# Mixture of depths as one loop over attention units, four sets of two batches, with its weights loaded a stage earlier

## The diff under test

`mixture_of_depths` is written anew. Four sets of two batches take the place of two sets of four; a product has 256 columns. All attention units (32) run in one loop of 42 steps, and `beside(i)` says which other products stand in a step: turning the rows ("X"), projections ("Q", "V") of a set two sets ahead, output products ("O"), the second turn ("T"), hidden products ("H"), the feed-forward's output ("F"), putting back ("B"). Only sets 0 and 1 are projected ahead of the loop. The stacks of two sets stand beside each other; a stack's row in DRAM is now a piece of 8 heads by 256 tokens of bf16 (4 KB), because the columns of W_qkv are reordered on the host; key stacks of set 0 are issued by ScalarE's queue. PSUM has two own banks for the hidden products, and one each for turned probabilities and attention outputs. The block's weights are allocated ahead of the cross attention and loaded in its third batch.

```diff
 # cross_attention
                 for b in range(B):
+                    if routed and b == 2:
+                        for dst, src in router.loads():
+                            sp.dma_start(dst, src).then_inc(depths_loaded, 16)
...
+                    if routed and b == 3:
+                        pool.wait_ge(depths_loaded, 16 * len(router.loads()))
+                        pool.tensor_scalar(router.wqkv[:, :, 0:D], router.wqkv[:, :, 0:D], HD ** -0.5, None, ALU.mult).then_inc(depths_scaled, 1)
 # mixture_of_depths
-    SB = 2
+    SB = 4
     BS = B // SB
+    T = P * BS
...
+        START = [("X", 0), ("Q", 0, 0), ("Q", 0, 1), ("V", 0), ("X", 1), ("Q", 1, 0), ("Q", 1, 1), ("V", 1)]
+        def beside(i):
+            work = []
+            for s in range(2, SB):
+                work += {SETU * (s - 2) + 1: [("X", s)], SETU * (s - 2) + 2: [("Q", s, 0)], SETU * (s - 2) + 3: [("Q", s, 1)],
+                         SETU * (s - 2) + 4: [("V", s)]}.get(i, [])
+            for q in range(B):
+                j = q // BS
+                ff_at = SETU * j + (15, 16)[q % BS]
+                work += {NG * q + 7: [("O", q)], ff_at: [("F", q)], ff_at + 1: [("B", q)]}.get(i, [])
+            for j in range(SB):
+                work += {SETU * j + 13: [("T", j)], SETU * j + 14: [("H", j)]}.get(i, [])
+            return work
+        STEPS = SETU * (SB - 1) + 18
...
+        def stack_rows(s, h, which):
+            stk, item = ((q_stack, 2 * h), (k_stack, 2 * h + 1))[which]
+            for r, count in ((0, 3), (3, 2), (5, 1)):
+                dst = stk[HD * r:HD * (r + count), s % 2, 8 * h:8 * h + 8, :].rearrange("r h t -> r (h t)")
+                if which == 0:
+                    yield dst, scratch[s % 2, item, 0:count].rearrange("c (d h) t -> (c d) (h t)", h=8)
+                else:
+                    yield dst, scratch[s % 2, item, 3 - count].rearrange("(d h) t -> d (h t)", h=8).unsqueeze(0).to_broadcast([count, HD, 8 * T])
 # sync
-                    for half in range(2):
-                        for stk, item, which in ((q_stack, 2 * half, Q_PART), (k_stack, 2 * half + 1, K_PART)):
-                            for r, part in enumerate(which):
-                                sp.dma_start(stk[HD * r:HD * r + HD, 8 * half:8 * half + 8, :],
-                                             scratch[item, :, part, :].rearrange("(h d) t -> d h t", d=HD)).then_inc(stacked, 16)
+                    for h in range(2):
+                        sp.wait_ge(part2_cut, 2 * s + h + 1)
+                        wait(sp, stacked[s % 2][h], 96 * (s // 2))
+                        for item in (2 * h, 2 * h + 1):
+                            sp.dma_start(scratch[s % 2, item].rearrange("c p t -> p c t"), parts[:, item]).then_inc(parts_stored[h], 16)
+                        sp.wait_ge(parts_stored[h], 32 * s + 32)
+                        wait(sp, score_full, SETU * (s - 1))
+                        for which in range(1 if s == 0 else 2):
+                            for dst, src in stack_rows(s, h, which):
+                                sp.dma_start(dst, src).then_inc(stacked[s % 2][h], 16)
 # scalar, ahead of the loop
+                features(0)
+                for h in range(2):
+                    first_part(0, h)
+                    second_part(0, h)
+                features(1)
+                stack_keys(0)
+                stack_keys(1)
+                for h in range(2):
+                    first_part(1, h)
+                    second_part(1, h)
 # tensor
-                project(0)
-                pe.wait_ge(rest_loaded, 16 * (3 + FT))
-                attend(0)
-                project(1)
-                feed_forward(0)
-                attend(1)
-                feed_forward(1)
+                for what, *of in START:
+                    WORK[what](*of)
                 pe.wait_ge(constants, 1 + GH)
+                for i in range(STEPS):
+                    if i < UNITS:
+                        scores(i)
+                    if 0 <= i - 2 < UNITS:
+                        turn_probs(i - 2)
+                    if 0 <= i - 3 < UNITS:
+                        with_values(i - 3)
+                    for what, *of in beside(i):
+                        WORK[what](*of)
```

More of the change, by code:

```diff
@@ L1512, in mixture_of_depths, with sb, ps @@
     with ExitStack() as ctx:
[L1513 to L1523, removed]
+        def sb(what, shape, dt=F32):
+            return ctx.enter_context(nc.sbuf_tensor(f"depths_{what}", shape, dt))
+        def ps(what, shape, dt=F32):
+            return ctx.enter_context(nc.psum_tensor(f"depths_{what}", shape, dt))
         delta = sb("delta", [P, B, D])
         r_rms = sb("r_rms", [P, 2, B])
[L1527 to L1536, removed]
+        rows_a, rows_b = sb("rows_a", [P, BS, D]), sb("rows_b", [P, BS, D])
+        xT_a, xT_b = sb("xT_a", [P, KD, T]), sb("xT_b", [P, KD, T])
+        parts = sb("parts", [P, 4, 3, T], BF16)
+        rest = sb("rest", [P, 2, 2, T])
+        q_stack, k_stack = sb("q_stack", [P, 2, H, T], BF16), sb("k_stack", [P, 2, H, T], BF16)
+        values = sb("values", [P, 3, BS, H, 32])
         causal4 = sb("causal4", [P, GH, P], BF16)
@@ L1549, in mixture_of_depths @@
[L1549 to L1556, removed]
+        turned_ps = ps("turned_ps", [P, S])
@@ new lines, in mixture_of_depths @@
+        out_ps = ps("out_ps", [P, S])
+        constants, ms_eps, rms_done = sem("constants"), sem("ms_eps"), sem("rms_done")
+        a_rows, a_turned, a_copied, qk_full, v_full, v_copied = (
+            sem(s) for s in ("a_rows", "a_turned", "a_copied", "qk_full", "v_full", "v_copied"))
+        part0_cut, rest_done, part1_cut, part2_cut = (sem(s) for s in ("part0_cut", "rest_done", "part1_cut", "part2_cut"))
+        parts_stored = [sem(f"parts_stored{h}") for h in range(2)]
+        stacked = [[sem(f"stacked{i}{h}") for h in range(2)] for i in range(2)]
@@ new lines, in mixture_of_depths @@
+        STEPS = SETU * (SB - 1) + 18
+        assert all(not beside(i) for i in (STEPS, STEPS + 1, STEPS + 2, STEPS + 3))
+        uses = []
+        for what, *of in START + [w for i in range(STEPS) for w in beside(i)]:
+            if what == "B":
+                uses += [("B", of[0], h) for h in range(2)]
+            elif what != "H":
+                uses.append((what, *of))
+        place = {use: m for m, use in enumerate(uses)}
+        assert len(place) == len(uses)
+        def bank(*use):
+            return general[:, place[use] % 2]
@@ L1644, in _ @@
-                attend(1)
-                pool.wait_ge(sq_done, 2 * BS)
-                r_rms_of(1, BS, BS, 3)
+                for s in range(2):
+                    for h in range(2):
+                        third_part(s, h)
+                for i in range(STEPS):
+                    if 0 <= i - 1 < UNITS:
+                        scale(i - 1)
+                    for what, *of in beside(i - 1):
+                        if what == "Q":
+                            third_part(*of)
+                        if what == "O" and of[0] % BS == BS - 1:
+                            j = of[0] // BS
+                            pool.wait_ge(sq_done, BS * j + BS)
+                            r_rms_of(1, BS * j, BS, 2 + j)
@@ new lines, in first_part, with second_part, exponentials @@
+                def first_part(s, h):
+                    act.wait_ge(qk_full, 2 * s + h + 1)
+                    wait(act, parts_stored[h], 32 * s)
+                    act.activation(parts[:, 2 * h:2 * h + 2, 0], halves(bank("Q", s, h)), ACT.Copy).then_inc(part0_cut, 1)
+                def second_part(s, h):
+                    act.wait_ge(rest_done, 2 * s + h + 1)
+                    act.activation(parts[:, 2 * h:2 * h + 2, 1], rest[:, h], ACT.Copy).then_inc(part1_cut, 1)
+                def exponentials(n):
+                    act.wait_ge(max_done, n + 1)
+                    wait(act, turned, n - 2)
+                    for g in range(GH):
+                        act.activation(probs[:, n % 3, g], score_ps[:, n % 2, P * g:P * g + P], ACT.Exp, bias=neg_max[:, n % 4, g:g + 1],
+                                       accum_out=sums[:, n % 4, g:g + 1]).then_inc(exp_done, 1)
@@ L1695, in feed_forward, with features2, gates @@
+                def features2(j):
+                    act.wait_ge(b_turned, j + 1)
+                    wait(act, hidden_full, FT * j)
+                    for k in range(KD):
+                        act.activation(xT_b[:, k], bank("T", j)[:, T * k:T * k + T], ACT.Copy, scale=gains[:, 1, k:k + 1]).then_inc(b_copied, 1)
+                def gates(j):
                     for f in range(FT):
-                        n = FT * s + f
+                        n, r = FT * j + f, rows_of(f)
                         act.wait_ge(hidden_full, n + 1)
@@ new lines, in _ @@
+                for h in range(2):
[4 more added lines that the diff above has]
+                stack_keys(1)
+                for h in range(2):
```

(181 more changed lines are left out.)

339 lines of the change are left out of this document (112 added, 227 removed).

## The computation

```python
def _L0_ffn_ref(x, w_router, W_qkv, W_out, g1, g2, W1, W2, W3):
    # H = 16 heads of HD = 16, CAP = 128 tokens of each batch, DFF = 682
    scores = x @ w_router
    _, idx = jax.lax.top_k(scores, CAP)
    x_sel = jnp.take_along_axis(x, idx[:, :, None], axis=1)
    h = rmsnorm(x_sel, g1)
    qkv = (h @ W_qkv.T).reshape(Bq, CAP, 3, H, HD)
    q, k, v = jnp.moveaxis(qkv, 2, 0)
    att = jnp.einsum('bqhd,bkhd->bhqk', q, k) / math.sqrt(HD)
    att = jnp.where(mask, -jnp.inf, att)          # causal among the chosen
    att = jax.nn.softmax(att, axis=-1)
    o = jnp.einsum('bhqk,bkhd->bqhd', att, v).reshape(Bq, CAP, Dq)
    x_attn = o @ W_out.T
    h2 = rmsnorm(x_sel + x_attn, g2)
    x_ff = jax.nn.silu(h2 @ W1.T) * (h2 @ W2.T) @ W3.T
    x_proc = x_sel + x_attn + x_ff
    return x.at[jnp.arange(Bq)[:, None], idx].set(x_proc)
...
x = x + _L0_ffn_ref(_layernorm(x, axis=-1), ...)
```

## Baseline

| what | value |
|---|---|
| time, median of 3 runs | 2638.91 us (2628.2 to 2640.23) |
| the profiled execution | 2641.58 us, span 2639.9 us |
| PE busy over the span | 2316.5 us (88%) |
| DVE, ACT, POOL busy | 1453.2, 1130.4, 730.5 us |
| mean granted PE clock | 0.932 |
| mixture of depths in the trace | from about 830.5 to 1086.5 us |
| PE busy in that stretch | 184.86 of 256 us, granted clock 0.86 |

### Profiler output for the unedited kernel

The page is one execution under the profiler, slowest core; times in us unless marked ns, Lnnn a source line. Parts: engine busy times, 40 slices in busy tenths (PEclk is TensorE's granted clock), DMA queues, the critical chain, the costliest instruction groups (busy, mean ns, idle before and its releaser), DMA issues. The chain is left out here.

```text
span 2639.9 us, 44230 instructions
## 1 busy us (share of the span) xinstructions
PE 2316.5 (88%) x13938; PEld 1441.3 (55%) x13939; DVE 1453.2 (55%) x3873; ACT 1130.4 (43%) x2659; POOL 730.5 (28%) x844
## 2 busy tenths in 40 slices
PE   5999999889984487789999999878898599999998
PEld 2455555445553344423333443345557399999997
DVE  4776766338763324477777767354444834333433
ACT  1665666423331324247777776522232033333332
POOL 3121111144322202232222222053321333333333
PEclk8999999899996799889999999888896799999999
DMA  5233222100002440222222222100007412222221
GB/s 152 86 91 93 74 86 86 35 5 5 5 1 73 52 72 1 48 79 68 68 71 64 66 68 73 37 8 9 6 4 259 145 33 34 36 34 35 35 35 25
DMA packets 134895, 148.76 MB, mean 56 GB/s; under 512 B 25374, under 2 KB 119240, under 8 KB 134600
## 3 DMA queue, kind: packets, MB, share of 16 engines
q1 hardware_dynamic: 119080, 127.23, 16.7%
q0 software_dynamic: 13680, 17.84, 4.2%
q10 hardware_dynamic: 1968, 1.60, 0.5%
HBM read 100.71 MB, written 46.01 MB: 56 GB/s over the span
## 5 line engine op out<-in xcount | busy, mean ns | idle before, releaser
L446 ACT ACTIVATE self_probs<-self_score_ps 128x512 f32<-128x512 f32 (+3 forms) x1024 | 481.1, 516 | 316.1 <-PE self_score_ps L807 163.6
L612 DVE TENSOR_REDUCE self_neg_max<-self_max_ps 128x1 f32<-128x512 f32 x512 | 328.9, 685 | 147.3 <-PE self_max_ps L793 141.9
L793 PE MATMUL self_max_ps<-self_k_stack,self_q_stack 96*128 96x512 bf16 (+3 forms) x1024 | 352.7, 349 | 33.9 <-DVE self_neg_max L609 16.7
L804 PE MATMUL self_score_ps<-self_q_stack,self_k_stack 99*128 99x512 bf16 (+3 forms) x1024 | 343.9, 344 | 1.6 <-ACT self_probs L446 1.6
L2212 ACT ACTIVATE x_stream<-experts_up_ps,experts_bias_now 128x128 f32<-128x128 f32 x568 | 162.0, 368 | 388.0 <-PE experts_up_ps L2433 388.0
L609 DVE CUSTOM_DVE_ANT_0 self_masked<-self_max_ps,self_later 128x128 f32<-128x128 f32 (+3 forms) x512 | 235.2, 488 | 125.6 <-PE self_max_ps L793 114.3
L2433 PEld LDWEIGHTS experts_up_ps<-experts_tileT,x_stream 128*128 128x128 f32 x2272 | 266.9, 193 | 5.0 <-issue 1.5
L2433 PE MATMUL experts_up_ps<-experts_tileT,x_stream 128*128 128x128 f32 x2272 | 267.4, 277 | 1.1 <-DVE x_stream L2349 1.1
L2443 PE MATMUL experts_down_ps<-experts_down,x_stream 128*128 x1136 | 256.8, 380 | 0.0
L818 PE MATMUL self_out_ps<-self_probs,self_values 128*32 128x512 f32 (+3 forms) x2048 | 231.9, 524 | 3.3 <-ACT self_probs L446 1.4
L2443 PEld LDWEIGHTS experts_down_ps<-experts_down,x_stream 128*128 128x128 f32 x1136 | 210.6, 190 | 25.5
(11 more groups left out here) (283 smaller groups left out, 3793.8 us busy)
## 6 DMA issues: line engine op xcount, KB each, us to landing
self_parts_dram<-self_parts SPq DMA_DIRECT2D x64, 384.0 KB, 2.3
self_q_stack<-self_parts_dram SPq DMA_DIRECT2D x384, 64.0 KB, 2.3
self_k_stack<-self_parts_dram SPq DMA_DIRECT2D x360, 64.0 KB, 2.3
experts_up<-moe_up_dram SPq DMA_DIRECT2D x8, 1024.0 KB, 8.2
experts_down<-moe_down_dram SPq DMA_DIRECT2D x8, 1024.0 KB, 10.6
x_stream<-x_dram SPq DMA_DIRECT2D x8, 512.0 KB, 8.3
expert_rows_dram<-experts_down SPq DMA_DIRECT2D x8, 512.0 KB, 6.2
out_dram<-x_stream SPq DMA_DIRECT2D x8, 512.0 KB, 8.2
```

Of the source, the lines that this page charges most:

```text
L446: act.activation(probs[:, i % 8, 0:w], score_ps[:, (16 * n + i) % 3, 0:w], ACT.Exp).then_inc(exp_done, 1)
L612: dve.tensor_reduce(neg_max[:, n % 2, t, h:h + 1], max_ps[:, i % 2, 0:w], AX, ALU.max, negate=True).then_inc(max_read, 1)
L793: last = pe.matmul(max_ps[:, i % 2, 0:w], q_stack[0:ROWS, h, P * t:P * t + P], k_stack[0:ROWS, h, 0:w], start=True, stop=True)
L804: last = pe.matmul(score_ps[:, m % 3, 0:w], k_stack[0:KROWS, head, P * j:P * j + P], q_stack[0:KROWS, head, S - w:S], start=True, stop=not ...
```

## On the chip

Faster: a run takes 1.1% less time than it did.

| | before | after |
|---|---|---|
| median | 2637.62 us (2628.2 to 2640.23) | 2607.44 us (2605.54 to 2607.74) |
| ratio | | 0.989, 95% interval 0.9865 to 0.9916 |
| span of the profiled execution | 2639.9 us | 2605.8 us |
| block starts (POOL's first work in it) | 830.92 | 831.05 |
| first scores | 884.56 | 863.84 |

The account below looks back on a forecast made before the run. Bounds: late weights and 3 MB of stacks ahead of first scores, then PE itself, 169.5 of 202.5 us busy. Minus 29 and minus 11, with 2 lost, gave 2639 - 38 = 2601 us, range 2583 to 2621.

Parts of the forecast that it names:

- both of its large terms: Between first cross attention and second self attention: minus 29 us up to first scores, minus 11 us of PE idle time.
- First scores at 25 in place of 54 us, minus 29: Start of the block: earlier weights and a quarter of the stack bytes bring first scores about 29 us sooner.
- the weights loaded a stage earlier, forecast at 8 us: Start of the block: loading its weights a stage earlier makes about 8 us go.
- Idle time behind the first scores 22 in place of 33 us, minus 11: Attention loop: work beside nearly every unit covers most waits for probabilities and rows, PE idle 11 us less.
- 2 us lost in the cross attention: First cross attention: the weight loads moved into it cost about 2 us.
- PE's columns as before: Block's matmuls: halved in width and doubled in number, PE's total of columns stays the same.
- The way to the other side, 1 us more at each of 42 steps: In-order loop: PE waits about 1 us more per step for exponentials or a bank, plus 44, 2645 us; slower 0.04.
- The sum: Whole kernel: minus 40 us, about 2 lost to weight loads, 2639 - 38 = 2601 us.

## Afterwards

### Why the prediction was right, and where its sizes were off

The main cause of the 30 us: PE starts its scores 20.8 us sooner after the block's start (32.8 in place of 53.6 us), because only the stacks of half the heads of one set of two batches, a quarter of the 3 MB, must be back from DRAM ahead of them, and because the block's weights are there when it starts. With the first scores held back until the stacks of two sets were in, 3 MB as before, and nothing else undone, the kernel took 2628.35 us, which returned 20.9 of the 30.2. (That hold put the first scores at 59.1 us, later than before the change, so the 20.9 are not the small set's exact share.) Of the 27.7 us that the block is shorter in the traces, the other 6.9 lie behind the first scores. The forecast of 2601 us came within 6 us of the measured 2607.44 with both of its large terms too big: the mechanism at the start was right, the closeness of the sum is in part luck.

- **First scores at 25 in place of 54 us, minus 29.** The direction and the cause held, the size was 20.8. Two parts were measured alone: the weights loaded a stage earlier, forecast at 8 us, took 6.9 us off when put into the old kernel by themselves; of the 11.9 us of PE's wait for the first rows, which the prediction laid to the weights, 7.3 were left there. The pieces of 4 KB, broken up into 512 bytes again, cost 8.5. (The parts overlap and are not added up.) The forecast left out what stands ahead of the first scores in PE's own program: the second set's projections, whose value product waited 10.0 us for ScalarE's cut. ScalarE stood 12.4 us meanwhile, because the issue of the second half's key stacks comes next in its program and that half's store of parts, issued behind the first half's stacks, took 7.7 us to be followed up, against 2.8 for the first. With both stores ahead of the stacks and nothing else changed the kernel took 2600.11 us and the block 7.1 us less. Moving ScalarE's issue out of the way alone (2609.51 us) helped nothing: its first scores came 6.6 us earlier, and the third unit then waited 6.0 us for the second half's stacks. The Trainium skill's page "DMA: Bandwidth & Descriptors", section "Issuing engines are not separate DMA queues", says that transfers issued by ScalarE and SyncE run on the same 16 engines and interleave, so that a second issuer saves only issue time. The trace agrees in so far as the store that met stacks from both queues took 7.7 us; but for the last 4 us of these the 16 engines were busy at a mean share of 0.13, so engines that are full do not explain it. A rival that no run tests: the key-stack copies are written with a block repeated three or two times as their outermost dimension, and only about two engines' worth of busy time (0.13 of 16) is seen while the store is late, or while the third unit's stacks are with the stores issued first (0.15). A run with these copies written without the repetition would settle it.
- **Idle time behind the first scores 22 in place of 33 us, minus 11.** It fell only by 4.2 us, to 28.8; the stretch fell by 6.9, since PE was also busy 2.5 us less. The step that failed is that work beside the attention units would cover most of the waits for probabilities and rows. The two waits before, behind the first scores:

```profile
PE depths_turned_ps L1872 <- POOL depths_probs L1635: 9.8, 15, 1.4
PE depths_general L1829 <- DVE depths_rows L1725: 9.5, 3, 4.1
```

  The wait for probabilities went from 9.8 to 8.9 us, and the one for rows, 9.5 us, came back as 10.8 at the feed-forward's rows, 2 to 3 us in each of the four sets. Most of the wait for probabilities lies ahead of the first feed-forward (863.84 to 911 us), where the first set's units have none beside them yet, 5.3 of the 8.9 us:

```profile
PE depths_turned_ps L1907 <- POOL depths_probs L1644: 5.3, 5, 1.9
```

  For the rows, the timeline of the kernel after shows the chain that PE waits for:

```profile
909.26 0.19 POOL L1633 TENSOR_SCALAR depths_mean_sq<-depths_mean_sq 128x2 f32<-128x2 f32 x1
...
909.54 0.70 POOL L1635 TENSOR_TENSOR depths_r_rms<-depths_mean_sq,minus_half 128x2 f32<-128x2 f32 x1
...
910.28 1.39 DVE L1768 TENSOR_SCALAR depths_rows_b<-depths_chosen,depths_r_rms 128x256 f32<-128x256 f32 x2 [0.98 <-POOL depths_r_rms L1635]
...
911.72 0.66 PE L1933 MATMUL depths_general<-ident,depths_rows_b 128*128 128x128 f32 x4 [3.17 <-DVE depths_rows_b L1768]
```

  The turn of these rows stands two steps behind the set's last output product in the loop, and each engine's program is in order, so PE waits in the middle of the loop as it did between stages. With the feed-forward of all sets behind the last unit, that is, with that mixing undone, the kernel took 2612.47 us: the mixing is worth about 5 us. The wait for probabilities grew by 6.9 us to 15.8 and the one of the putting back by 3.1, and the one for the feed-forward's rows fell by 5.0. So feed-forward beside the units does cover waits for probabilities; why the new loop without it has 15.8 us of them, where the kernel before had 9.8, stays open. What did shrink are the small joints: the waits before other than these two add up to 11.3 us, those after to 5.8, and the largest of them, 3.5 us of score products for exponentials, is 0.4 after.
- **2 us lost in the cross attention.** Not seen in the two traces compared: the block starts at 831.05 in place of 830.92 us. In five of the seven traces with the weights loaded there it starts between 830.91 and 831.06, in the other two at 833.0 and 833.2; why, is not known.
- **PE's columns as before.** Held: 167.0 us busy in place of 169.5 behind the first scores, with half as wide and twice as many products.
- **The way to the other side, 1 us more at each of 42 steps.** Did not come: 28.8 us idle are 0.7 us for each step in all.
- **The sum.** The forecast of 2601 us was 6.4 us low. 8 us were missing at the start and 4 in the loop, and 2 came back from the cross attention: 10.3 in the block. Against that, the times fell by 2.5 us more than the block did in the traces, and the median before was 1.4 us under the 2639 that the sum began from. Neither was a term of the sum; the first goes with the later stage, whose granted clock differs between the traces.

Open: why the second cross attention was granted 0.89 in the profile of before and 0.91 or 0.92 in all others. It wasn't tried, and as early weights alone in the old kernel had 0.91 too, the block's order is not needed for it.

### What to carry to other kernels

When a stage sends data out to DRAM and back ahead of its first product, ask what the first product itself has to have back, and cut the first set small. Issue a store that a later transfer needs ahead of bulk reads on its queue (here 7.3 us of kernel time), and look at the DMA share while a transfer is late: at 0.13 it is not short of engines. ScalarE, which issued a transfer behind a semaphore, did no arithmetic for 12.4 us; but look for what it waits on before moving the issue, since moving it alone gained nothing here. Where PE is already busy for most of a stretch (here 169.5 of 202.5 us), interleaving more work into it is worth little (here about 5 us); ask which chain each remaining wait hangs on.

### What was not expected of the hardware

A store of two 192 KB pieces was followed by the next transfer after 2.8 us alone, 7.7 us behind the first half's stacks, and 9.6 us in the kernel with the later key issue. The Trainium skill's page "DMA: Bandwidth & Descriptors", section "Queues, rings and completion order", says that a semaphore's increment lands only after every earlier write of its DMA engine, across its queues; no run here tests it, and in the last 4 us of the 7.7 bytes of both queues still moved, at a share of 0.13.

The same eight matmuls took 1.89 us at a granted clock of 1.00 and 3.78 at 0.50, after PE had stood idle for 9.96 us.

The length of one unchanged stage went with its granted clock: 299.5 us at 0.89, about 293.5 at 0.91, about 290 at 0.92.
